# Cross attention: maxima read through PSUM buffers that run on over the tiles, row sums inverted on GpSimd

### What is the reference?

```python
q = (x @ Wq + bq).reshape(1, B * N, H, hd)          # 2048 tokens, 16 heads of 32
kv = (cond @ Wkv + bkv).reshape(1, -1, 2, H, hd)
...
q = _fq_sym(q, axis=-1); k = _fq_sym(k, axis=-1); v = _fq_sym(v, axis=2)   # rounded to 8 bits
attn = jnp.einsum('bhqd,bhkd->bhqk', q, k)          # 2048 x 2048 scores a head
attn = jax.nn.softmax(attn.astype(jnp.float32), axis=-1)
attn = _fq_unsigned(attn, axis=-1)                  # row maximum / 255 is the step
out = jnp.einsum('bhqk,bhkd->bhqd', attn, v)
```

### Which lines change?

The pieces no longer start anew at each tile. They run on over tiles and heads and alternate strictly: 1024 columns into `seen0`, 512 into `seen1`. Three tiles are eight pieces where they were nine. A piece that holds the end of one tile and the beginning of the next gives two maxima in one instruction. The maxima of six tiles have columns in one `top`. Sum and inverse of the row sums move from VectorE to GpSimd, where the inverse is a power of -1; they stand after the next head's fifth tile, and the staging of the next values moves from there to two tiles later.

```diff
-LOOKS = 3
+UNITS_OF = (2, 1)
+TOPS = 6
...
-        seen_ready = p.sem("seen_ready"); seen_read = p.sem("seen_read")
+        seen_ready = p.sem("seen_ready"); inv_ready = p.sem("inv_ready"); both_ready = p.sem("both_ready"); seen_read = p.sem("seen_read")
-        chain_o = p.sem("chain_o")
...
-        top = [p.sb(f"top{s}", [P, LOOKS]) for s in range(RING)]
+        top = p.sb("top", [P, TOPS * 3])
+        minus_one = p.sb("minus_one", [P, TT])
...
-        def look(t, k):
-            first = t % 2
-            sizes = (2 * D, D, D) if first == 0 else (D, 2 * D, D)
-            return seen[(first + k) % 2], sum(sizes[:k]), sizes[k]
+        PER_TILE = T // D
+        looks, first_look, last_look, parts = [], {}, {}, {}
+        at = 0
+        while at < H * TT * PER_TILE:
+            units = list(range(at, min(at + UNITS_OF[len(looks) % 2], H * TT * PER_TILE)))
+            for g in sorted({u // PER_TILE for u in units}):
+                first_look.setdefault(g, len(looks))
+                last_look[g] = len(looks)
+                parts[g] = parts.get(g, 0) + 1
+            looks.append([(u // PER_TILE, u % PER_TILE) for u in units])
+            at += len(units)
+        def column(i, g):
+            return 3 * (g % TOPS) + i - first_look[g]
...
-            def score_to_see(h, s, t, k, fresh=False):
-                out, at, n = look(t, k)
-                if not fresh:
-                    pe.wait_ge(seen_read, ONE + h * LOOKS * TT + LOOKS * t + k - 1)
-                score(out, s, t, at, n).then_inc(seen_ready, 1)
+            def see(i):
+                if i >= 2:
+                    pe.wait_ge(seen_read, ONE + i - 1)
+                for c, (g, u) in enumerate(looks[i]):
+                    if g % TT == 0 and u == 0 and g > 0:
+                        up = g // TT
+                        pe.wait_ge(loaded[up % SLOTS], ONE + (up - up % SLOTS) * 32 + 96)
+                    ins = score(seen[i % 2][:, c * D:(c + 1) * D], g // TT % SLOTS, g % TT, u * D, D)
+                ins.then_inc(seen_ready, 1)
...
-                up = (s + 1) % SLOTS
-                    def see(k):
-                        if t + AHEAD < TT:
-                            score_to_see(h, s, t + AHEAD, k)
-                        elif not last:
-                            score_to_see(h + 1, up, t + AHEAD - TT, k)
-                    if t + AHEAD == TT and not last:
-                        pe.wait_ge(loaded[up], ONE + (h + 1 - up) * 32 + 96)
+                    g = h * TT + t
+                    todo = []
+                    if g + AHEAD < H * TT:
+                        todo = list(range(last_look[g + AHEAD - 1] + 1, last_look[g + AHEAD] + 1))
-                    see(0)
+                    for i in todo[:1]:
+                        see(i)
-                    see(1)
+                    for i in todo[1:2]:
+                        see(i)
-                    see(2)
+                    for i in todo[2:]:
+                        see(i)
-            for t in range(AHEAD):
-                for k in range(LOOKS):
-                    score_to_see(0, 0, t, k, LOOKS * t + k < 2)
+            for i in range(last_look[AHEAD - 1] + 1):
+                see(i)
...
-            def finish(h, s):
-                chain = Chain(v, chain_o, 2, h)
-                v.wait_ge(exp_done, ONE + (h + 1) * 2 * TT)
-                chain(v.tensor_tensor(both[:, :], total[s][:, 0, :], total[s][:, 1, :], ALU.add))
-                chain(v.reciprocal(inv[:, :], both[:, :]))
-                chain.end()
+            def finish(h):
+                v.wait_ge(inv_ready, ONE + h + 1)
...
-                    if t >= RING or not first:
-                        v.wait_ge(bias_ready, ONE + h * TT + t - RING + 1)
-                    for k in range(LOOKS):
-                        scores, _, n = look(t, k)
-                        v.wait_ge(seen_ready, ONE + h * LOOKS * TT + LOOKS * t + k + 1)
-                        ins = v.tensor_reduce(top[t % RING][:, k:k + 1], scores[:, 0:n], AX.X, ALU.max)\
-                            .then_inc(seen_read, 1)
+                    g = h * TT + t
+                    for i in range(last_look[g - 1] + 1 if g else 0, last_look[g] + 1):
+                        for at, _ in looks[i]:
+                            if i == first_look[at] and at >= TOPS:
+                                v.wait_ge(bias_ready, ONE + at - TOPS + 1)
+                        v.wait_ge(seen_ready, ONE + i + 1)
+                        if looks[i][0][0] == looks[i][-1][0]:
+                            out = top[:, column(i, g):column(i, g) + 1]
+                            scores = seen[i % 2][:, 0:len(looks[i]) * D]
+                        else:
+                            out = top[:, column(i, g):column(i, g) + 2]
+                            scores = seen[i % 2][:, :].rearrange("p (k d) -> p k d", d=D)
+                        v.tensor_reduce(out, scores, AX.X, ALU.max).then_inc(seen_read, 1)
-                        finish(h - 1, (s - 1) % SLOTS)
+                        finish(h - 1)
-            finish(H - 1, (H - 1) % SLOTS)
+            finish(H - 1)
...
+            def invert(h, s):
+                g.wait_ge(exp_done, ONE + (h + 1) * 2 * TT)
+                g.sem_inc(waited, 1)
+                if h > 0:
+                    g.wait_ge(o_read, ONE + h)
+                    g.sem_inc(waited, 1)
+                g.tensor_tensor(both[:, :], total[s][:, 0, :], total[s][:, 1, :], ALU.add).then_inc(both_ready, 1)
+                g.wait_ge(both_ready, ONE + h + 1)
+                g.sem_inc(waited, 1)
+                g.tensor_tensor(inv[:, :], both[:, :], minus_one[:, :], ALU.pow).then_inc(inv_ready, 1)
...
-                    g.wait_ge(seen_read, ONE + h * LOOKS * TT + LOOKS * (t + 1))
+                    tile = h * TT + t
+                    g.wait_ge(seen_read, ONE + last_look[tile] + 1)
-                    here = top[t % RING]
-                    g.tensor_scalar(low[t % RING][:, :], here[:, 0:1], here[:, 1:2], here[:, 2:3], ALU.max, ALU.max)\
+                    at = 3 * (tile % TOPS)
+                    g.tensor_scalar(low[t % RING][:, :], top[:, at:at + 1], top[:, at + 1:at + 2],
+                                    top[:, at + parts[tile] - 1:at + parts[tile]], ALU.max, ALU.max)\
...
-                    if t == RING and not last:
+                    if t == RING and not first:
+                        invert(h - 1, (s - 1) % SLOTS)
+                    if t == RING + 2 and not last:
+            g.memset(minus_one[:, :], -1.0)
+            invert(H - 1, (H - 1) % SLOTS)
```

### What does the profiler show before the change?

How to read it: one execution, slowest core, us unless ns; L and a number is a source line. 1 busy time by engine, 2 the same in 40 slices (tenths; PEclk the granted TensorE clock), 3 DMA queues, 4 the chain that set the end, 5 groups by cost and what they waited for, 6 DMA issues and landing times. The chain is left out here.

```text
span 3314.3 us, 51834 instructions
## 1 busy us (share of the span) xinstructions
PE 2918.7 (88%) x19136; PEld 1906.2 (58%) x19136; DVE 2049.0 (62%) x2551; ACT 1528.0 (46%) x2911; POOL 1009.3 (30%) x937
## 2 busy tenths in 40 slices
PE   7999588788888888879999899999976999989998
PEld 5666355434444444436666677777753656556665
DVE  4787554579999998671111199999996223234443
ACT  3444212179999988631111366666652111113333
POOL 0000034346666665420000167666675000000000
PEclk9999799989999999889999999999986999989999
DMA  2010212268888879640003111111113510100000
GB/s 86 27 38 26 96 47 74 73 125 165 164 169 168 168 163 192 154 140 13 25 25 123 45 45 52 52 51 52 45 45 121 93 38 26 58 19 26 25 14 25
DMA packets 497941, 256.57 MB, mean 77 GB/s; under 512 B 412112, under 2 KB 449616, under 8 KB 496208
## 3 DMA queue, kind: packets, MB, share of 16 engines
q1 hardware_dynamic: 487456, 247.66, 29.6%
q0 software_dynamic: 10288, 6.29, 1.3%
HBM read 121.65 MB, written 33.69 MB: 47 GB/s over the span
## 5 line engine op out<-in xcount | busy, mean ns | idle before, releaser
L1063 DVE TENSOR_REDUCE xh_top<-xh_seen 128x1 f32<-128x512 f32 (+1 forms) x768 | 631.9, 863 | 56.4 <-PE xh_seen L965 42.4
L1035 ACT ACTIVATE xh_prob<-xh_sc,xh_bias,xh_scale 128x1024 int16<-128x1024 f32 (+1 forms) x512 | 610.3, 1202 | 74.4 <-PE xh_sc L965 70.8
L1929 POOL TENSOR_TENSOR ss_state<-ss_du,ss_b_all 128x1024 f32<-128x1024 f32 x128 | 376.2, 2945 | 264.3 <-PE ss_turned L1649 187.9
L965 PE MATMUL xh_seen<-xh_kT,xh_qT 96*128 96x512 bf16 x1024 | 355.3, 389 | 79.4 <-DVE xh_top L1063 77.3
L1969 DVE TENSOR_TENSOR_SCAN ss_state<-ss_decay,ss_state 128x1024 f32<-128x1024 f32 x128 | 377.4, 2949 | 34.5 <-ACT ss_decay L1828 34.5
L965 PE MATMUL xh_sc<-xh_kT,xh_qT 96*128 96x512 bf16 x1024 | 310.7, 385 | 1.3 <-ACT xh_prob L1035 1.3
L1089 POOL CAST xh_probT<-xh_pairs 128x2048 int16<-128x2048 uint8 x128 | 242.0, 1891 | 18.8 <-DMA xh_pairs<-xh_prob 10.8
L1656 PE MATMUL ss_bank<-ss_xc,hold_w_conv 128*128 128x256 f32 x1024 | 237.8, 389 | 0.7 <-ACT ss_xc L1840 0.7
L965 PEld LDWEIGHTS xh_seen<-xh_kT,xh_qT 96*128 96x128 bf16 x1024 | 89.9, 97 | 239.1 <-DVE xh_top L1063 215.4
L1828 ACT ACTIVATE ss_decay<-ss_delta,ss_a 128x255 f32<-128x255 f32 x512 | 210.8, 496 | 25.8 <-DVE ss_state L1969 25.5
L1656 PEld LDWEIGHTS ss_bank<-ss_xc,hold_w_conv 128*128 128x128 f32 x1024 | 195.8, 195 | 29.0 <-ACT ss_xc L1840 1.1
(11 more groups left out here) (281 smaller groups left out, 4971.5 us busy)
## 6 DMA issues: line engine op xcount, KB each, us to landing
ss_b_all<-ss_states SPq DMA_DIRECT2D x8, 2048.0 KB, 7.2
xa_kT<-xp_kT SPq DMA_DIRECT2D x8, 768.0 KB, 6.0
xh_qT<-xa_qT SPq DMA_DIRECT2D x48, 128.0 KB, 3.3
xh_kT<-xa_kT SPq DMA_DIRECT2D x48, 128.0 KB, 3.4
sa_x<-in_x SPq DMA_DIRECT2D x8, 512.0 KB, 3.9
sa_y<-in_x SPq DMA_DIRECT2D x8, 512.0 KB, 4.9
x_after_self_attention<-sa_y_out SPq DMA_DIRECT2D x8, 512.0 KB, 3.0
xp_x<-x_after_self_attention SPq DMA_DIRECT2D x8, 512.0 KB, 6.5
```

The costliest lines, as they stand in the source:

```text
L965: ins = pe.matmul(out[:, c * D:(c + 1) * D], qT[s][:, t * P:(t + 1) * P], kT[s][:, at + c * D:at + (c + 1) * D], start=True, stop=True)
L1035: act.activation(out, scores, ACT.Exp, bias=bias[t % RING][:, :], scale=scale[s][:, t:t + 1], accum_out=total[s][:, half, t:t + 1]).then_i ...
L1063: ins = v.tensor_reduce(top[t % RING][:, k:k + 1], scores[:, 0:n], AX.X, ALU.max)\
L1929: g.tensor_tensor(state[k % RING][:, :, :], du[s][:, :, :], spread(b_all[s][:, k, :], KD), ALU.mult)\
```

### How long did it take before?

| | us |
|---|---|
| median of three runs (lowest, highest) | 3316.24 (3316.19, 3316.78) |
| profiled execution, its own time / its span | 3316.07 / 3314.3 |
| first and last start of the maxima of `cross_heads` | 674.1, 1367.2 |
| busy from 900 to 1000 us: TensorE / VectorE / ScalarE / GpSimd | 86.14 / 94.97 / 90.91 / 60.77 |
| mean granted TensorE clock from 900 to 1000 us | 1.00 |

### Faster or slower?

New time over old: 1.0187, so slower.

The changed kernel takes 3379.64 us (median of five runs, 3376.92 to 3381.09) beside 3316.78 us for the kernel before: +62.9 us, a ratio of 1.0187 with a 95% interval of 1.0176 to 1.0198. The profiled execution has a span of 3377.8 us. The maxima start at 674.0 us as before and the last one starts at 1426.4 instead of 1367.2, and the last scaling of a head at 1440.1 instead of 1378.1: 62.0 us of the loss lie in the stage of the heads.

What follows compares the result with a forecast made beforehand. In the heads, the two PSUM score buffers that TensorE refills were to set the pace. Slow power: 12 - 8 + 25 = +29 us; fast: +4 to +14; weighing slow somewhat more gave about +22, 3338 us, range 3316 to 3364.

Steps and rivals of the forecast that it cites:

- the power: End of each head, inverse on GpSimd: 2.67 us in the median, 0.70 at best, taken from the output stage.
- the wide reads: VectorE's maxima in the heads: every read of the first buffer becomes wide, 7.96 us for three tiles, 0.14 more.
- a slow power: GpSimd at a head's end: 2.67 us, ready near 1010.7, so VectorE waits 1.7 us a head.
- a slow sum of +29: Whole-kernel total if the power is slow: 12 - 8 + 25 = +29 us; with a fast one +4 to +14.
- The wait: VectorE waiting for GpSimd's inverse at each head's end: 1.7 us a head, some 25 us in all.
- The looks: Score reads in the heads: four rounds of 1.99 us for three tiles against 7.82, +12 us over 256 tiles.
- TensorE's order: Heads: TensorE's other work must fit between refills in a less even order, adding up to 10 us.
- The saving on VectorE: End of each head: sum and reciprocal leave VectorE, saving 0.49 us, or 8 us in sixteen heads.
- The rival that all gaps vanish: Heads: earlier refills remove all 0.17 us gaps; with a fast power some 3290 us; chance of faster 0.13.

### Why was the prediction wrong?

The prediction said 3338 us with a range of 3316 to 3364; 3379.64 was measured. Its direction was right, and it named the two costs that were there, the power and the wide reads. The terms for them were too small, and a third term, what follows VectorE's wait, was missing.

**Main cause: the power on GpSimd, about 45 to 51 of the 63 us.** With the sum and the power on GpSimd and the pieces cut as before, the kernel took 3368.8 us beside 3317.5; with the new pieces and the sum and the reciprocal back on VectorE it took 3335.4; with the power replaced by a multiply, and nothing else, the changed kernel fell from 3379.6 to 3330.6. The prediction took 2.67 us for a slow power and 0.70 for a fast one, from another stage, and gave the fast one about a third of the weight, so that a slow sum of +29 was cut to +22; even the +29 is less than half of what was measured. The power took 2.93 us in all sixteen heads (2.922 to 2.934), and a multiply of the same shape 0.218.

**The wait was undersized.** VectorE was to wait 1.7 us a head, 25 in all; it waited 32.6 us in fifteen heads, 2.17 in the mean. With the pieces cut as before it waited 2.12 us in most heads: the power took 2.93 us instead of 2.67, and 0.47 us instead of 0.35 went by from the end of the bias to the start of the power (964.34 to 964.81). With the new pieces the wait lies between 1.12 and 2.81, as the end of the tile that starts the power shifts against the tile that needs it.

**What follows the wait was left out.** This is the step that failed outright: the sum stopped at VectorE. TensorE needs the scaled buffer before it can go on with the values, and its list is in order, so it waited 33.6 us as well (7.0 with the reciprocal back on VectorE). ScalarE waited for scores in turn: 2.93 us behind one head, and 127.4 us over the stage beside 86.7 with the reciprocal back and 70.8 before. The granted clock behind such a halt was 0.52 instead of 1.00. From one scaling of a head to the next it takes 46.81 us with the power (736.54 to 1345.05, thirteen heads) and 43.49 with the multiply in its place (737.55 to 1302.95), 3.32 more; 2.21 of them are the wait itself. So 1.1 us a head, some 17 us, came behind the wait, and with the 32.6 of the wait they make up the 49.0 that the multiply gave back, to within 1 us.

Behind the five short waits the trace shows what these 1.1 us are. Where the clock stayed at 1.00, the next head, its own wait taken off, took 42.73 and 42.72 us, as with the multiply (42.84 and 42.67), though TensorE had waited 1.29 and 1.35 us. Where it fell, behind waits of TensorE of 1.35 and 1.36 us, the next head took 43.43 to 44.03, which is 0.8 to 1.4 us more than with the multiply. So behind a short wait the cost came with the lower clock alone. Behind the ten long waits the clock always fell, and its share is not told apart from that of TensorE's halt. GpSimd's other work, late by the power, held up nobody more: TensorE waited 64.3 us for unpacked tiles, 68.1 with the reciprocal back on VectorE, and the trace shows no wait of ScalarE for a bias.

**The looks: the sign was right, the term was near.** The looks are the reads of the scores for the maxima. The argument was that a wide read with its refill and a narrow read makes a round of 1.99 us, and that four rounds for three tiles are 7.96 us against 7.82, +12 us, with up to 10 more for TensorE's order. Three tiles took 8.11. With one matmul left out of each wide refill they took 7.48 to 7.60 and the kernel 3294.7 us, though VectorE read as much as before; with half of TensorE's matmuls by the values left out they took 8.07. So the refill sets the round. The other 0.15 came mostly from one place in TensorE's list, where a wide look stands behind a score piece that waits for ScalarE; with that look put ahead of it three tiles took 8.00. Alone, with the sum and the reciprocal back on VectorE, the looks cost 18.0 us, less than 0.29 x 85 = 25 for the steady tiles, because the end of a head became cheaper: from one scaling to the next it takes 44.00 us (781.08 to 1309.05, twelve heads), and 44.00 less 16 tiles at 8.11 / 3 leaves 0.75 us, where 42.84 less 16 tiles at 7.82 / 3 left 1.13. That VectorE's work there hides in the longer gaps is the likely reason; it was not tried by itself.

**The saving on VectorE** of 0.49 us a head was put at 8 us. With the multiply on GpSimd, where no wait is left, it brought 4.8 us (3335.4 to 3330.6), together with the later staging of the next values.

**The rival that all gaps vanish** and the kernel takes some 3290 us had no support: VectorE's wait for looks rose from 42.4 to 89.2 us over the stage, to 74.8 with the reciprocal back on VectorE. Only half a refill, with scores left out, came near that time (3294.7).

### What carries over to other kernels?

Price an operation that moves to another engine by its duration there, and then ask who waits for the result and who waits for that one: here 2.93 us in place of 0.25 stopped three engines, and TensorE ran at half its clock for 3 to 7 us behind thirteen of fifteen heads. The page "GPSIMD Engine Reference" of the Trainium skill, section 4.1, sends elementwise sums, products and maxima to VectorE and puts GpSimd at about two times slower for two inputs. Here a sum of 128x16 took 0.22 us on GpSimd and 0.16 on VectorE, so less than two times. The power took 2.93 us against 0.25 for VectorE's reciprocal, nearly twelve times. With two buffers of unequal size that are read in turn, compare the refill of the large one with the read of the small one: 0.71 against 0.60 us is a gap in every round, and making every round such a round cost more than the one instruction in nine that it saved.

### What did the runs show of the hardware?

The power took 2.93 us for 16 elements a partition in every head. For two elements it takes 0.70 us in the self attention, where GpSimd does nothing else, and 2.68 in the median of the output stage. There it took 0.71 us straight behind an addition (at 1468.19) and 2.71 behind another power (at 1533.01), so the work just ahead of it does not decide the time alone. What makes it slow, and whether an earlier start would hide it, was not tried.

In the changed kernel TensorE halted for the scaled buffer at fifteen ends of heads. Behind the ten halts of 2.61 to 2.78 us the granted clock fell to 0.50 each time. Of the five halts of 1.29 to 1.36 us, three were followed by 0.50 and two by the full clock; what decides between them stays open. Leaving out work made the kernel slower: with half of the matmuls by the values gone, TensorE's granted clock fell to 0.50 behind six ends of heads (from 1050 to 1053 us at one of them), where it had stayed at 1.00, and the kernel took 3344.3 us instead of 3335.4; 8.3 us of that lie in the heads behind those six ends.
